# Streaming a matrix through ten small buffers instead of two large ones in the last stage of a four-network GNN

## The edit

The ring keeps its room (20 blocks of 512 fp16 for each partition), but is cut into ten places of two blocks, not two places of ten. Each place has its own semaphore. A load brings one unit of 256 KB rather than five of 1280 KB, in 325 loads instead of 65, and waits until the unit ten before it is widened. In a partition, a load's contiguous run in device memory is 2 KB instead of 10 KB. The loop of window 0 that issues the small second matrix follows the new size: a load of the ring is followed by one of these transfers, not five. `CD` is used nowhere else.

```diff
-CD = 10
+CD = 2
+RINGD = 10
...
-        ring = sb("ring", [128, 2, CD, 512], f16)
+        ring = sb("ring", [128, RINGD, CD, 512], f16)
...
             for cc in range(NB // CD * NGD):
                 W, c = divmod(cc, NB // CD)
-                if cc >= 2:
-                    widened(sp, CD // CH * (cc - 1) - 1)
-                    sp.wait_ge(ring_ld[cc % 2], 16 * (cc // 2))
-                sp.dma_start(ring[:, cc % 2, :, :], cmat[W * 6400:(W + 1) * 6400, :].rearrange("(p i) c -> p i c", i=NB)
-                             [:, CD * c:CD * c + CD, :]).then_inc(ring_ld[cc % 2], 16)
+                if cc >= RINGD:
+                    widened(sp, CD // CH * (cc - RINGD + 1) - 1)
+                    sp.wait_ge(ring_ld[cc % RINGD], 16 * (cc // RINGD))
+                sp.dma_start(ring[:, cc % RINGD, :, :], cmat[W * 6400:(W + 1) * 6400, :].rearrange("(p i) c -> p i c", i=NB)
+                             [:, CD * c:CD * c + CD, :]).then_inc(ring_ld[cc % RINGD], 16)
                 if W == 0:
                     for m in range(CD // CH * c, CD // CH * (c + 1)):
                         if m >= 2:
...
             for u in range(2, NU, 3):
                 cc, W = u // (CD // CH), u // NCHUNK
-                pool.wait_ge(ring_ld[cc % 2], 16 * (cc // 2 + 1))
+                pool.wait_ge(ring_ld[cc % RINGD], 16 * (cc // RINGD + 1))
...
-                nc.gpsimd.tensor_copy(ringf[0:PB, u % RINGL, :, 0:width(W)], ring[0:PB, cc % 2, at:at + CH, 0:width(W)])\
+                nc.gpsimd.tensor_copy(ringf[0:PB, u % RINGL, :, 0:width(W)], ring[0:PB, cc % RINGD, at:at + CH, 0:width(W)])\
...
                 if u < NU and u % 3 != 2:
-                    act.wait_ge(ring_ld[cc % 2], 16 * (cc // 2 + 1))
+                    act.wait_ge(ring_ld[cc % RINGD], 16 * (cc // RINGD + 1))
...
-                    nc.scalar.copy(ringf[0:PB, u % RINGL, :, 0:width(W)], ring[0:PB, cc % 2, at:at + CH, 0:width(W)])\
+                    nc.scalar.copy(ringf[0:PB, u % RINGL, :, 0:width(W)], ring[0:PB, cc % RINGD, at:at + CH, 0:width(W)])\
...
-                 some(["ring_ld0_late", "ring_ld1_late"], two), some(["aux_ld0_late", "aux_ld1_late"], two),
+                 some([f"ring_ld{j}_late" for j in range(RINGD)], two), some(["aux_ld0_late", "aux_ld1_late"], two),
```

## The program it belongs to

```python
def _L3_gnn_ref(x, edge_index, W, b, a):
    src_l = jnp.concatenate([src, loop]); dst_l = jnp.concatenate([dst, loop])
    deg = jax.ops.segment_sum(jnp.ones_like(src_l, dtype=x.dtype), dst_l, num_segments=n)
    dinv = deg ** (-0.5)
    norm = dinv[src_l] * dinv[dst_l]
    h = x @ W
    agg = jax.ops.segment_sum(h[src_l] * norm[:, None], dst_l, num_segments=n)
    out = agg + b
    return jnp.where(out > 0, out, a * out)
...
x = _layernorm(x + _L3_gnn_ref(...), axis=-1)
```

## Where the time went without the edit

| | |
|---|---|
| median of 3 runs | 6722.1 us (6715.64 to 6728.89) |
| profiled execution, its own time | 6734.77 us |
| its span in the trace | 6733.0 us |
| fourth network's product, first matmul to last | 6344.7 to 6721.9 us of the span |
| PE busy over the whole span | 5636.4 us (84%) |
| matmuls on the ring in the fourth network (L2106) | x1300, 309.2 us busy, 391 ns mean of one |
| idle of PE just before them | 69.3 us, of it 56.9 us ended by ACT |
| loads of the ring (L1623) | x65, 1280 KB each |

### Profiler output for the unedited kernel

One profiled execution on the slowest core, in us unless ns is written; L12 is line 12 of the kernel. 1 busy time (PEld: TensorE's weight loads), 2 busy tenths in 40 slices (PEclk: granted clock), 3 DMA queues, 4 the chain that ended last, 5 costly groups with the idle time before them and its releaser, 6 DMA issues. The chain is left out here.

```text
span 6733.0 us, 97299 instructions
## 1 busy us (share of the span) xinstructions
PE 5636.4 (84%) x27325; PEld 4353.6 (65%) x27354; DVE 3057.8 (45%) x11258; ACT 2726.3 (40%) x5299; POOL 2791.3 (41%) x3046
## 2 busy tenths in 40 slices
PE   1188869998789998799996999969999777777698
PEld 1022848877677777688775888845445666666576
DVE  6199624443234466366663566543002333333444
ACT  1199035544345554355553555521002222222465
POOL 2166766650000055265553566100001777777232
PEclk9599579999799999899997999979999999999899
DMA  8955254699999778777778677556997111111266
GB/s 344 312 191 200 6 98 140 183 313 319 313 316 331 254 220 233 200 216 219 213 223 218 199 207 210 147 127 211 309 311 244 52 52 52 52 52 52 75 252 231
DMA packets 668545, 1329.65 MB, mean 197 GB/s; under 512 B 145408, under 2 KB 263355, under 8 KB 638147
## 3 DMA queue, kind: packets, MB, share of 16 engines
q1 hardware_dynamic: 501465, 1055.74, 48.8%
q0 software_dynamic: 108896, 192.06, 10.7%
q10 hardware_dynamic: 57786, 77.15, 3.8%
HBM read 902.31 MB, written 423.51 MB: 197 GB/s over the span
## 5 line engine op out<-in xcount | busy, mean ns | idle before, releaser
L908 PE MATMUL PSL<-ringf,Y 125*128 125x500 f32 (+1 forms) x10400 | 2674.2, 402 | 197.1 <-ACT ringf L650 189.3
L908 PEld LDWEIGHTS PSL<-ringf,Y 125*128 125x128 f32 x10400 | 1925.8, 195 | 535.0 <-ACT ringf L650 211.8
L650 ACT CAST ringf<-ring 125x1000 fp32r<-125x1000 f16 (+1 forms) x1300 | 1254.3, 994 | 688.6 <-DMA ring<-cmat 605.5
L492 POOL DMA_INDIRECT wmat<-w_val,w_at x784 | 796.9, 1016 | 1709.8 <-DVE alike_r L1343 1471.8
L464 POOL DMA_INDIRECT cmat<-cnt,idx x784 | 779.5, 994 | 453.5 <-DMA cmat<-cnt,idx 222.6
L1663 POOL DMA_INDIRECT G_late<-table_d,idx_ring_late x832 | 791.9, 952 | 257.7 <-issue 228.3
L1938 PE MATMUL PS<-HR_late,slots_late 125*128 x1664 | 386.1, 314 | 236.0 <-DMA G_late<-table_d,idx_ring_late 223.2
L2185 DVE TENSOR_TENSOR HR_late<-PS,HR_late 125x128 f32 x832 | 242.4, 291 | 672.6 <-PE PS L1948 481.8
L1257 DVE TENSOR_TENSOR ts<-PSL,r_b 125x256 f32<-125x256 f32 x200 | 85.0, 425 | 916.5 <-PE PSL L844 916.5
L1938 PEld LDWEIGHTS PS<-HR_late,slots_late 125*128 125x128 f32 x1664 | 251.7, 191 | 346.0 <-issue 340.9
L502 ACT ACTIVATE junk_a<-PSL,one 128x128 bf16<-128x128 f32 (+2 forms) x784 | 340.2, 474 | 254.9 <-PE PSL L757 253.7
(11 more groups left out here) (390 smaller groups left out, 8147.6 us busy)
## 6 DMA issues: line engine op xcount, KB each, us to landing
ring<-cmat SPq DMA_DIRECT2D x1300, 256.0 KB
wmat<-nought SPq DMA_DIRECT2D x338, 512.0 KB
A_late<-wmat SPq DMA_DIRECT2D x85, 1024.0 KB
HR_late<-wmat SPq DMA_DIRECT2D x84, 1024.0 KB, 4.9
cmat<-z SPq DMA_DIRECT2D x13, 6400.0 KB, 48.8
ring_late<-cmat SPq DMA_DIRECT2D x65, 1280.0 KB
alike_r<-alike POOLq DMA_DIRECT2D x196, 354.0 KB, 4.7
alike<-junk_d SPq DMA_DIRECT2D x28, 2464.0 KB, 9.4
```

What stands on the lines that cost most here:

```text
L492: pool.indirect_dma_start(welem, bass.IndirectOffsetOnAxis(ap=w_at[:, q % 4, s:s + 1], axis=0), w_val[:, q % 4, s:s + 1], None).then_inc(w ...
L650: nc.scalar.copy(ringf[0:PB, q % RINGF, :, 0:width(W)], ring[0:PB, q % RING, :, 0:width(W)])\
L908: ins = nc.tensor.matmul(PS[:, 2 * (W % 2) + half, 0:width(W)], Y[0:PB, st, piece, half * 128:half * 128 + 128], ringf[0:PB, q % RINGF, st ...
```

## Measured

The edit saved 0.56% of the run time.

The changed kernel takes 6688.0 us (median of 4 runs, 6673.5 to 6691.2) against 6725.5 us of the kernel before on the same chip: a ratio of 0.9944, 95% interval 0.9932 to 0.9956, or about 37 us less. The prediction had the direction, but 6704 us and a range that ends at 6693: half of the gain was missed.

What follows compares the result with a forecast made beforehand. TensorE's own work was taken as the bound once ring waits go. Gains of 15 us (windows 1 to 11), 4 (last window) and 2 (window 0) make 21, less 3 for gaps: 6722 - 18 = 6704 us, range 6693 to 6715.

Steps and rivals of the forecast that it cites:

- the mechanism: Fourth network's product: ScalarE waits 89.2 us for whole ring places to land, TensorE runs dry; ten places keep loads ahead.
- The eleven windows: Windows 1 to 11, 6400 to 6697 us: 25.6 us each against 27.0 before, about 15 us gained.
- TensorE's own work in a window: A hundred matmuls at 4.73 us per twenty, 23.7 us, plus some 2 us for corrections and weight product: 25.6 us.
- the 3 us taken off for gaps that stay: Whole product: 3 us subtracted from the summed gain of 21 us for TensorE gaps that remain.
- Window 0: Product's first window, TensorE busy 49.5 of 56 us: small transfers no longer queue behind 1280 KB, 2 us gained.
- The last window: Product's end, TensorE busy 18.9 of 25 us: the gap of 3.88 us would close, 4 us gained.
- smaller loads keep up: Ring loads: a window needs 260 GB/s; 256 KB loads earlier moved 299 GB/s, enough with little to spare.
- the strongest case against the change: 256 KB loads alone back to back reach only about 225 GB/s: windows take 29.5 us, kernel near 6750 us; no separate chance.
- The chances: Whole kernel: faster by over 0.2% 0.70, within 0.2% 0.23, slower 0.07; the range holds in 8 cases of 10.

## Review

### Why the prediction was wrong: the mechanism held, the sizes did not

**The main cause, as foreseen in kind.** Before, a place of ten blocks landed, was widened, and only then was asked for again, with only one other place to cover the landing. Two places took 299.5/55 x 2 = 10.9 us a round, against 2 x 272.9/55 = 9.9 us that TensorE needs. The chain of waits showed 5.6 to 7.9 us for a landing; ScalarE's share of widening a place (3.8 us for four units) comes on top. The change covered the landing, and TensorE's eleven windows fell from 299.5 to 272.9 us. That is shown, not argued, each time on the kernel with small places: requests back in bursts left eleven windows at 272.6 us, use of whole groups of five only left them at 274.4 us, but the two together made 315.5 us (16 us of it a cost of the small loads, over the 299.5 us of the same schedule with large ones). And the old kernel with a third large place, large loads and no finer steps at all, made them in 273.2 us and the whole kernel in 0.9944 of the time before, the ratio of the change itself. The granularity as such is not the cause. It gives either an earlier request or an earlier use, and one of them is enough.

**The eleven windows were put at 15 us less 3; they gave 26.6 us.** This is the step that failed: TensorE's own work in a window, which is what remains when the waits are gone, was put at 25.6 us. The prediction took 4.73 us for a burst of twenty matmuls, made a hundred of it, 23.7 us, and added an estimate of 2 us for the corrections and the product with the weights. But the 4.73 us of a burst hold the full 0.39 us of its last matmul once; the pitch is (4.73 - 0.39)/19 = 0.228 us, and 0.224 us in a burst of 72. A hundred matmuls, four corrections and the 0.79 us of the weight product are 104 x 0.224 + 0.79 = 24.1 us, not 25.6. Measured after the change: 24.23 us in a window without a gap, 24.8 in the mean, gaps that stay included. Against that mean, 25.6 is 8.7 us too much over eleven windows. The profile before had the warning: TensorE was busy for 274.1 of the 297 us that stood for those windows, so its own work could not be the 281.6 us that eleven times 25.6 make. Another 2.5 us were lost by dividing 297 us, cut too short, by eleven, where the windows took 299.5 us; and the 3 us taken off for gaps that stay came off a gain that was already too small. The Trainium skill says, in "TensorE: Matmul & The Clock Gate", under "Step-by-step: what each phase is for", that the drain of one matmul overlaps the fill of the next, so that a stream pays the columns alone; the trace agrees in kind, with 0.388 us for one against 0.224 us from start to start.

**Window 0 was put at 2 us; it gave 5.9 us.** The reason named was that small transfers queue behind 1280 KB. That the order of requests matters is shown: with it alone put back, five loads of the ring and then five small ones, 3.8 of the 5.9 us were lost again, and there TensorE did wait up to 2.68 us for the small matrix. But in the kernel before, each gap stood at the first unit of a place and ended with the ring's own load, which the prediction did not see. Of the last one, the place was free at 6371.04 us, and SyncE issued its load only at 6380.86, behind five small transfers that waited for their two places; a small transfer queued behind that load was used 0.3 us later still. The 2 us had no sum behind them, though TensorE was idle for 6.5 us of that stretch; and not only idle time was lost. The last gap of window 0 was followed by this:

```profile
6384.89 0.83 PE L2118 MATMUL PS<-Y_late,auxf_late 125*98 125x128 f32 x8
6388.40 2.01 PE L2106 MATMUL PS<-ringf_late,Y_late 125*128 125x500 f32 x4 [2.68 <-issue]
6390.21 1.47 PE L2118 MATMUL PS<-Y_late,auxf_late 125*98 125x128 f32 x8
6391.47 1.98 PE L2106 MATMUL PS<-ringf_late,Y_late 125*128 125x500 f32 x4
```

and the windows view, for the 6 us up to the gap's end and the 6 us behind it:

```profile
6382.32:6388.40 6.08, 3.40 (x26) 2.94 (x26) 0.00 (x0) 1.72 (x4) 1.12 (x2) 0.97 0.60 236
6388.40:6394.52 6.12, 6.12 (x24) 5.35 (x25) 0.00 (x0) 2.47 (x4) 0.86 (x1) 0.50 0.40 93
```

The granted clock is 0.50 behind the gap, so the two units there took 6.1 us instead of 3.2: the gap of 2.7 us cost another 2.9 us. In all, TensorE's idle time in this part fell from 5.8 to 1.3 us, and its busy time by 1.3 us.

**The last window was put at 4 us; it gave 4.8 us**, for the reason named: the gap of 3.88 us in it is gone, and TensorE's idle time there fell from 5.8 to 1.7 us.

**That smaller loads keep up held, but they are not free.** The estimate was 299 GB/s from an earlier stage, and the strongest case against the change was that the small loads reach only 225. In the changed kernel 68.41 MB took 82.3% of 250 us, 332 GB/s, where loads of 1280 KB ran at 361 GB/s while busy. TensorE asks for less, so this cost is hidden. With before's schedule around the same small loads it was not: the kernel then took 1.0045 of the time before. The Trainium skill, in "DMA: Bandwidth & Descriptors" under "Rules for kernel authors", asks for 1 MiB or more in a DMA for full bandwidth; the two rates agree with that in direction, though here the contiguous runs shrank along with the loads, from 10 to 2 KB. The rule would have pointed the wrong way for the change as a whole, since bandwidth was not what bounded it.

**The chances.** 0.70 for faster by over 0.2% was on the right side, but the range, 6693 to 6715 us around 6704, was built on a floor that TensorE could beat. The kernel took 6688.0 us: 37 us gained, where 18 were forecast.

### What to carry to other kernels

When a ring is reloaded by whole places, add up one place's landing and its use, divide by the number of places, and compare with what the engine that bounds needs. Do it for the slowest landing too, not for the median alone: half the room failed mostly behind each window's store, where a load took up to 8.6 us. If the sum is too large, an earlier request, an earlier use or one more place are three cures for the same gap, and any one may be enough (272.6, 274.4 and 273.2 us here against 299.5). Cutting the places finer keeps the room but costs DMA rate, and with half the room it lost (315.4 us). Look also at what stands ahead of a load in the program of the engine that issues it: one was 9.8 us late there. Take an engine's floor from the start-to-start pitch inside a long burst, never from a burst's length over its count, hold it against the busy time that the profile gives, and count a gap on TensorE with the slow stretch that follows it.

### What the runs showed of the hardware that was not expected

- A gap of 2.68 us on TensorE was followed by 6.1 us at a granted clock of 0.50, its level of 1.2 GHz rather than 2.4. Four matmuls then took 2.01 us instead of 1.12. In the run with only the order of window 0 put back, a gap of the same 2.68 us was followed by 4.0 us at 0.57, so the cost of such a gap is not fixed.
- With ten places of 256 KB the median landing was 4.6 us, and 5.2 to 6.2 us within 4 us of a store of 250 KB on the same queue. With five places the landings in the chain of waits were 2.9 to 5.0 us, but a load right behind a store was used only 5.9 to 8.6 us after its issue.
- 256 KB loads with runs of 2 KB moved 329 to 332 GB/s while the DMA engines were busy, 1280 KB loads with runs of 10 KB moved 361 GB/s. Five small ones took SyncE 2.22 us to issue, one large one 0.32 us.
